# Flamingo layer, first stage: V turned by column-tiled matmuls into one block-diagonal bank, and the stage's loop written out

**Profile.** How to read it: one execution, slowest core, us unless ns; L and a number is a source line. 1 busy time by engine, 2 the same in 40 slices (tenths; PEclk the granted TensorE clock), 3 DMA queues, 4 the chain that set the end, 5 groups by cost and what they waited for, 6 DMA issues and landing times.

```text
span 1710.3 us, 31730 instructions
## 1 busy us (share of the span) xinstructions
PE 1523.0 (89%) x12113; PEld 761.4 (45%) x12240; DVE 919.2 (54%) x1868; ACT 780.5 (46%) x1743; POOL 430.5 (25%) x523
## 2 busy tenths in 40 slices
PE   6568888887888888886899999999999999999997
PEld 3334444343434443333344444444444444444443
DVE  2368888787878888676653333322333233333332
ACT  1448888787878887775621121112111121112110
POOL 1165555555555555332210000000000000000000
PEclk9889999999999999897999999999999999999999
DMA  9211111111111100205810000000000000000000
GB/s 350 83 53 39 51 51 51 51 51 51 51 51 51 50 26 27 87 26 186 282 51 25 1 25 25 25 7 18 25 25 25 0 25 25 25 0 25 25 13 13
DMA packets 30553, 88.32 MB, mean 52 GB/s; under 512 B 4592, under 2 KB 5360, under 8 KB 30448
## 3 DMA queue, kind: packets, MB, share of 16 engines
q1 hardware_dynamic: 22672, 65.12, 10.9%
q10 hardware_dynamic: 7776, 21.70, 3.3%
HBM read 67.93 MB, written 18.87 MB: 51 GB/s over the span
## 4 chain that ended last, share of the span: by engine, by line
PE 47%; issue 4%; DVE 1%; DMA 1%; ACT 1%; POOL 0%; POOLq 0%; ACTq 0%; DVEq 0%
PE yb L1284 22%; PE ub L1257 22%; PE tb L1269 2%; PE xbank L1232 1%; PE lb L1296 0%; DMA x_tiles<-in_up_w 0%; DMA inv_up_or_beta<-in_up_w 0%; DMA xT<-in_up_w 0%; DVE up_lo L1156 0%; DVE expert_lo L1156 0%; DVE xT L1143 0%; DVE st L1116 0%; DVE down_lo L1156 0%; ACT up_hi L1068 0%; DVE rw L1171 0%
## 5 line engine op out<-in xcount | busy, mean ns | idle before, releaser
L473 ACT ACTIVATE vbd<-tbank 32x128 f32<-32x128 f32 x1024 | 274.0, 268 | 63.0 <-PE tbank L778 40.1
L1257 PE MATMUL ub<-up_hi,xT 128*128 128x512 bf16 x1008 | 238.9, 380 | 4.3 <-issue 3.5
L1284 PE MATMUL yb<-down_hi,hT 128*128 128x512 bf16 x1006 | 236.6, 380 | 5.5 <-issue 4.7
L1149 DVE COPY hT<-tb 128x1024 bf16<-128x1024 bf16 x80 | 55.3, 691 | 288.5 <-PE tb L1269 288.5
L373 POOL TENSOR_SCALAR kz<-kp,headmask 128x528 f32<-128x528 f32 (+1 forms) x256 | 193.9, 777 | 0.0
L1088 ACT ACTIVATE rl<-ub 128x512 f32<-128x512 f32 x64 | 38.1, 596 | 301.5 <-PE ub L1257 301.5
L1049 POOL TENSOR_TENSOR st<-st,neg_half 128x1 f32<-128x1 f32 x16 | 23.4, 1460 | 586.9 <-DVE st L1121 586.9
L1083 ACT ACTIVATE hf<-ub,rw 128x512 f32<-128x512 f32 x16 | 11.0, 687 | 339.5 <-DVE rw L1171 339.5
L1257 PEld LDWEIGHTS ub<-up_hi,xT 128*128 128x128 bf16 x1024 | 98.8, 98 | 117.7 <-issue 4.6
L1284 PEld LDWEIGHTS yb<-down_hi,hT 128*128 128x128 bf16 x1024 | 98.1, 98 | 114.5 <-issue 5.3
L1257 PE MATMUL ub<-up_lo,xT 128*128 128x512 bf16 x512 | 122.2, 382 | 0.0
(11 more groups left out here) (206 smaller groups left out, 2516.2 us busy)
## 6 DMA issues: line engine op xcount, KB each, us to landing
x_tiles<-in_x SPq DMA_DIRECT2D x16, 512.0 KB, 4.4
ctxa<-in_ctx SPq DMA_DIRECT2D x16, 512.0 KB, 5.3
ctxc<-in_ctx SPq DMA_DIRECT2D x16, 512.0 KB, 3.5
x_scratch<-x3o ACTq DMA_DIRECT2D x16, 512.0 KB, 2.8
x_tiles<-x_scratch SPq DMA_DIRECT2D x16, 512.0 KB, 3.3
out<-x_tiles ACTq DMA_DIRECT2D x16, 512.0 KB, 2.7
fc<-in_fc_w SPq DMA_DIRECT2D x1, 2048.0 KB, 15.2
stage<-in_gate_t SPq DMA_DIRECT2D x1, 2048.0 KB, 24.0
```

The source lines that it names most:

```text
L473: act.activation(vbd[j % 2][k][r, u, :, 0:HD], vwin[r, P * k:P * k + P].rearrange("p (h d) -> p h d", d=HD), ACT.Copy).then_inc(S["vbd_rea ...
L1149: dve.tensor_copy(hT[q][:].rearrange("p a k n -> p (a k n)"), tb[:, q, :]).then_inc(S["hT_copied"], 1)
L1257: ins = pe.matmul(ub[:, (ch + p) % 2, :], xT[p][xa][:, k, :], w[wa][:, k, c0:c0 + HALF], start=(q == 0 and k == 0), stop=(q == 2 and k == ...
L1284: ins = pe.matmul(yb[:, HALF * h:HALF * h + HALF], hT[(ch + p) % 2][:, xa, k, :], w[wa][:, k0 + k, HALF * h:HALF * h + HALF], start=(ch == ...
```

**Timings so far.**

- three runs: 1717.08, 1711.96, 1716.29 us
- span of the profiled execution, first to last instruction: 1710.3 us
- busy over the span: PE, DVE, ACT, POOL: 1523.0, 919.2, 780.5, 430.5 us
- busy from 130 to 400 us: PE, DVE, ACT, POOL: 231.36, 226.09, 233.02, 143.65 us of 270
- first and last copy of a projected V (one a tile): 119.6 and 747.7 us

**Computes.**

```python
x = x + tanh(g_xattn[0]) * xattn0(ctx, ctx, layernorm(x))   # softmax over a 128x128 similarity, per tile
x = x + tanh(g_ffn[0])   * quantised_ffn(layernorm(x))      # int8-like gate, up, down
x = x + tanh(g_xattn[1]) * xattn1(layernorm(x), ctx)
x = x + tanh(g_ffn[1])   * moe(layernorm(x))                # the second stage of the kernel

def xattn1(x, cond):                  # x, cond: 128 channels x 1024 positions per tile, 8 heads of 16 channels
    q, k, v = Wq@x + bq, Wk@cond + bk, Wv@cond + bv
    k, v = pad(k, 8, 7), pad(v, 8, 7)                        # zeros on both sides, after the bias
    dots[h, t, w] = sum_d q[h, d, t] * k[h, d, t + w] / 4    # window of 16 positions
    attn = softmax(dots, over w)
    o[h, d, t] = sum_w attn[h, t, w] * v[h, d, t + w]
    return Wo@o + bo
```

**Modification.** V is no longer projected as a whole tile. The context is loaded into a padded tile (two buffers), and for each half block k four matmuls take 32 padded positions each as weights against wv and write four diagonal blocks of a bank that was cleared once; one copy of 128 x 512 moves the bank, zeros and all, into the block-diagonal operand. The bias of V is put through Wo once, ahead of the loop, into the output bias; at the two padded ends an extra matmul takes it out again. The transposed context comes from the host by DMA, so TensorE's transposes of it and ScalarE's copy are gone. The turned activations of the quantised layer move from the old bank into big0, both in slot 5. The loop of the first stage is written out.

```diff
 def steps(eng, tiles, lag, step):
-    lead = lag + 2
-    for i in range(lead):
-        step(i, i % 2, i // 2)
-    with eng.Fori(lead // 2, tiles // 2 - 1) as turn:
-        for parity in range(2):
-            step(turn * 2 + parity, parity, turn)
-    for i in range(tiles - 2, tiles + lag):
+    for i in range(tiles + lag):
         step(i, i % 2, i // 2)
...
-            tbank = psum("tbank", [P, D], BF16)
-            vwin = tbank[:].bitcast(F32)
+            vbank = psum("vbank", [P, HALF])
+            big0b = big0[:].bitcast(BF16)
...
+                        sp.wait_ge(S["sim_done"], a)
+                        sp.dma_start(ctxT[:], ctx_t[a]).then_inc(ctxT_in, 16)
...
+                def window(n, q, k):                         # ScalarE
+                    act.wait_ge(S["vT_done"], 2 * n + k + 1)
+                    if positive(n - 1):
+                        act.wait_ge(S["pv_done"], n - 1)
+                    act.activation(vbd[q][k][:].rearrange("p u h d -> p (u h) d")[:, :, 0:HD],
+                                   vbank[:].rearrange("p (v d) -> p v d", d=HD), ACT.Copy).then_inc(S["vbd_ready"], 1)
...
-                            for k in range(2):
-                                for u in range(4):
-                                    r = slice(32 * u, 32 * u + 32)
-                                    act.activation(vbd[j % 2][k][r, u, :, 0:HD],
-                                                   vwin[r, P * k:P * k + P].rearrange("p (h d) -> p h d", d=HD),
-                                                   ACT.Copy).then_inc(S["vbd_ready"], 1)
-                        if C and s == 0:
-                            act.wait_ge(S["v_done"], c + 1)
-                            if positive(c):
-                                act.wait_ge(S["vT_done"], c * NB)
-                            act.activation(vp[:, PAD:PAD + D], big0[:], ACT.Identity, bias=bvc[:]) \
-                                .then_inc(S["v_copied"], 1)
+                            window(t * NB + j, j % 2, 0)
                         if C:                                # exp of block s
...
-                            act.activation(ctxT[:].rearrange("p k n -> p (k n)"), big1[:], ACT.Copy) \
-                                .then_inc(S["ctxT_copied"], 1)
+                        if on:
+                            window(t * NB + j, j % 2, 1)
...
-                        if B and s in (4, 5):
-                            n = s - 4
...
+                        if B and s == 5:
+                            for n in range(2):
+                                act.wait_ge(S["qT_done"], 2 * b + n + 1)
...
+                                act.activation(qT[n][:].rearrange("p k n -> p (k n)"), big0b[:, D * n:D * n + D],
+                                               ACT.Copy).then_inc(S["qT_copied"], 1)
...
+                def window(t, j, k):                         # TensorE
+                    n = t * NB + j
+                    src = ctxc[t % 2]
+                    if n == 0 and k == 0:
+                        pe.wait_ge(S["vbank_clear"], 1)
+                    if positive(2 * n + k):
+                        pe.wait_ge(S["vbd_ready"], 2 * n + k)
+                    for u in range(4):
+                        t0 = P * j + SUB * (u + k)
+                        left, right = j + u + k == 0, j == NB - 1 and u + k == 4
+                        dst = vbank[SUB * u:SUB * u + SUB, P * u:P * u + P]
+                        ins = pe.matmul(dst, src[:, t0:t0 + SUB], wv[:], start=True, stop=not (left or right),
+                                        skip_group_check=True)
+                        if left or right:
+                            ins = pe.matmul(dst, padsel[:, int(right), :], nbv[:], start=False, stop=True,
+                                            skip_group_check=True)
+                    ins.then_inc(S["vT_done"], 1)
...
-                            for k in range(2):
-                                ins = pe.transpose(vwin[:, P * k:P * k + P],
-                                                   vp[:, P * j + 32 * k:P * j + 32 * k + P], ident[:])
-                            ins.then_inc(S["vT_done"], 1)
-                        if C and s == 0:
-                            pe.wait_ge(S["gu_read"], min(b, T) if isinstance(b, int) else b)
-                            pe.wait_ge(S["k_copied"], c + 1)
-                            project(big0, wv, ctxc).then_inc(S["v_done"], 1)
+                            window(t, j, 0)
...
-                            transposes(big1, ctxa[p], KD, ident).then_inc(S["ctxT_done"], 1)
...
-                            transposes(tbank, qi, KI, identb).then_inc(S["qiT_done"], 1)
+                            transposes(big0b, qi, KI, identb).then_inc(S["qiT_done"], 1)
+                        if on:
+                            window(t, j, 1)
...
+                            for n in range(2):
+                                pe.wait_ge(S["qx_ready"], 2 * b + n + 1)
+                                transposes(big0b[:, D * n:D * n + D], qx[n], KD, identb).then_inc(S["qT_done"], 1)
```

More of the change, by code:

```diff
@@ L86, in flamingo @@
              inv_inter, wq_t, bq, wk_t, bk, wv_t, bv, wo_t, bo, router_w, up_w, down_w, fc1_w, fc2_w,
-             expert_w, ln_gamma, ln_beta, ident_in, band_in, heads_in, product_dram, x3_dram, out):
+             expert_w, ln_gamma, ln_beta, ident_in, band_in, heads_in, ctx_t, bv_perm, padsel_in, product_dram, x3_dram, out):
     T, _, D = x.shape
@@ L95, in flamingo @@
     KH = D // 2 + WINDOW
-    UV = D + 2 * PAD + 32
+    UC = D + 2 * PAD + 16
     with ExitStack() as outer:
@@ L133, in flamingo @@
             wq, wk, wv, wo = (sb(n, [P, P]) for n in ("wq", "wk", "wv", "wo"))
-            bqc, bkc, bvc, boc = (sb(n, [P, 1]) for n in ("bqc", "bkc", "bvc", "boc"))
+            bqc, bkc, boc = (sb(n, [P, 1]) for n in ("bqc", "bkc", "boc"))
+            bvp = sb("bvp", [P, 2])
+            padsel, nbv = sb("padsel", [P, 2, SUB]), sb("nbv", [P, P])
+            ctxT = sb("ctxT", [P, KD, P])
+            ctxc = [sb(f"ctxc{p}", [P, UC]) for p in range(2)]
             roundc, neg_inv, pos_inv, epsc = (sb(n, [P, 1]) for n in ("roundc", "neg_inv", "pos_inv", "epsc"))
@@ L141, in flamingo @@
             kp = sb("kp", [P, UP])
-            vp = sb("vp", [P, UV])
             with ExitStack() as tmp:
@@ L156, in flamingo @@
                 x_in, ctxa_in = [sem("x_in0"), sem("x_in1")], [sem("ctxa_in0"), sem("ctxa_in1")]
+                ctxT_in, pads_clear, nbv_in, wo_scaled, bo_done = (sem(n) for n in ("ctxT_in", "pads_clear", "nbv_in",
+                                                                                   "wo_scaled", "bo_done"))
                 stage_in = [sem("stage_in0"), sem("stage_in1")]
@@ L166, in flamingo @@
                          (wq[:], wq_t), (wk[:], wk_t), (wv[:], wv_t), (wo[:], wo_t),
-                         (bqc[:], col(bq)), (bkc[:], col(bk)), (bvc[:], col(bv)), (boc[:], col(bo)),
+                         (bqc[:], col(bq)), (bkc[:], col(bk)), (bvp[:], bv_perm), (boc[:], col(bo)),
+                         (padsel[:], padsel_in),
                          (gates[:, 0:2], row(g_xattn)), (gates[:, 2:4], row(g_ffn))]
@@ L177, in _ @@
                     sp.dma_start(ctxa[0][:], ctx_in[0]).then_inc(ctxa_in[0], 16)
+                    sp.dma_start(ctxT[:], ctx_t[0]).then_inc(ctxT_in, 16)
                     for n, (dst, src, w) in enumerate(big):
@@ L191, in _ @@
                     pool.memset(kp[:], 0.0)
-                    pool.memset(vp[:], 0.0)
+                    pool.memset(nbv[:], 0.0).then_inc(pads_clear, 1)
+                    for p in range(2):
+                        pool.memset(ctxc[p][:], 0.0)
                     for p in range(2):
@@ L201, in _ @@
                         act.dma_start(dst, src).then_inc(consts_in, 16)
+                    act.wait_ge(pads_clear, 1)
+                    act.dma_start(nbv[0:1, :], bv.rearrange("(a n) -> a n", a=1)).then_inc(nbv_in, 16)
                     act.wait_ge(consts_in, 16 * len(loads))
@@ L227, in _ @@
                     dve.tensor_scalar(wsu[:], wsu[:], 0.5, None, ALU.mult)
-                    dve.tensor_scalar(wo[:], wo[:], gates[:, 1:2], None, ALU.mult)
-                    dve.tensor_scalar(boc[:], boc[:], gates[:, 1:2], None, ALU.mult)
+                    dve.tensor_scalar(wo[:], wo[:], gates[:, 1:2], None, ALU.mult).then_inc(wo_scaled, 1)
+                    dve.wait_ge(nbv_in, 16)
+                    dve.tensor_scalar(nbv[0:1, :], nbv[0:1, :], -1.0, None, ALU.mult)
+                    dve.wait_ge(bo_done, 1)
+                    dve.scalar_tensor_tensor(boc[:], boc[:], gates[:, 1:2], pbanks[:, 0, 0:1], ALU.mult, ALU.add)
                     dve.tensor_scalar(bqc[:], bqc[:], HD ** -0.5, None, ALU.mult)
@@ L248, in _ @@
                         ins.then_inc(product_done, 1)
+                    pe.wait_ge(wo_scaled, 1)
+                    pe.wait_ge(product_copied, 1)
```

(116 more changed lines are left out.)

**After the run.** New time over old: 1.0113, so slower.

The changed kernel takes 1734.97 us, the median of four runs (1733.74 to 1737.23), against 1716.68 us before in the same session (four runs, 1711.96 to 1718.9). The ratio is 1.0113, with a 95% interval of 1.0094 to 1.0132: 1.1% slower, and outside the predicted range of 1602 to 1688 us.

The account below looks back on a forecast made before the run. ScalarE was taken as the limit before, DVE after. Shorter steps over some 16 steps, loop stall included, give about 65 us, plus 5 us for filling and draining the pipeline: 1646 us, range 1602 to 1688.

Parts of the forecast that it names:

- ScalarE set the pace before: First stage, kernel before: ScalarE limits the 41.9 us step, as TensorE's transposes wait for its V copies, its largest group.
- The new copy at 0.63 us: ScalarE's V copy of 128 x 512: about 0.63 us each, 1.26 us a block, saving 0.88 us a block, 7.0 a step.
- DVE's 36 us with short waits make a step of 37.5 to 38 us: First stage after the change: DVE keeps 36 us a step and becomes the limit; steps fall from 41.9 us.
- The strongest way to the other side: V bank filled twice a block, TensorE waiting: 256 half blocks at 0.5 us cost 128 us, kernel about 1775; slower 0.08.
- TensorE's work about the same: TensorE, first stage: loses V projection (about 2 us) and context transposes; eight small matmuls cost about as much as two transposes.
- The loop's stall at 19 us: First stage's loop: writing it out removes a stall of 4.7 us in each of four turns, 19 us.

**Why the prediction was wrong.**

**The main cause.** The new V bank is one bank and is filled and emptied twice a block of 128 positions, once for each half. TensorE, in its program order, can't fill the second half before ScalarE has copied out the first, and it stood for 110.1 us of the stage before its V matmuls for that reason. With a second V bank, its room taken from another buffer, this wait is 1.6 us and the kernel takes 1627.2 us; with the room taken in the same way but one V bank left it takes 1733.9. The missing bank costs 107 us, its half-clock stretches included. That is more than all the change gives: with the second bank the kernel takes 85 us less than the kernel before in the same session (1712.6).

**ScalarE set the pace before: right as to its V copies.** With them cut from eight to two a block and nothing else changed, the kernel of before with its loop written out went from 1695.8 to 1615.5 us. That it was ScalarE's work, and not the bank that its copies hold, isn't shown: ScalarE was busy for 36.0 of the 40.7 us of a step, and TensorE waited for its V copies, out of a single bank there too, for 43.5 of 400 us, a wait that is gone with two copies. Read in this way, the kernel before already had the trouble that the change doubled.

**The new copy at 0.63 us: right.** It took 0.594 (128 partitions by 512 elements). ScalarE fell from 36.0 to 25.4 us a step, where 27 was forecast.

**DVE's 36 us with short waits make a step of 37.5 to 38 us: this step failed.** DVE's work was right, 35 us a step, and with the bank doubled the sum comes out: 37.0 us a step and 1627.2 us in all, inside the predicted range. But with one bank the waits are not short. TensorE stands 7.1 us a step for the V copies (from 449 to 495 us, six waits), and DVE, busy 35.4 us of 44.4, is left idle for 9.0. Of the 7.1 us, 3.0 fall at one place in the step: there ScalarE's copy of the first half stands in its order behind a rounding that waits 2.78 us for DVE and behind the copy of the normalised tile. The step came to 44.4 us. The sum priced the copies by how long ScalarE works on them; how long the bank is held while TensorE needs it stood only in the rival that follows, and not in the sum.

**The strongest way to the other side: it came true.** The prediction named just this, one V bank filled and emptied twice a block, at 0.5 us for each of 256 half blocks. TensorE's 110.1 us are 0.43 us each. The kernel came out at 1735 us and not at the 1775 of this rival, since the bank cost 107 us and not 128, and the rest of the change gave about 85 and not 70. A slower kernel got a chance of 0.08, and the rows gave no ground for so little: in the kernel before, TensorE's transposes already waited for the V copies out of the shared bank (14.5 us of weight loads in 160 us), with one fill by V a block. Doubling V's fills ought to have counted for more. The Trainium skill, "Perfetto Trace Analysis", section "Matmuls", says that independent groups of matmuls should rotate through different PSUM banks, so that one is emptied while the next is filled; the trace agrees, with 110.2 us of waiting at one bank and 1.6 at two.

**TensorE's work about the same: right in kind, but it runs slower.** With one bank TensorE is busy 36.9 us a step and with two 34.8, for the same instructions. In eleven of twelve steps the 3.0 us wait is followed by 3.4 us at the lower of its two clock levels (granted clock 0.50 to 0.54, mean 0.96 over such a step); with two banks, where its matmuls wait for no engine longer than 1.4 us between 175 and 580 us, it stays at 1.00. After the first 3.0 us wait the clock did not fall, and what decides that is open.

**The loop's stall at 19 us: right, by luck in its two factors.** Written out alone, the kernel gains 17 us. The sum took four turns of 4.7 us; the trace has three stalls of about 6.4 us (steps of 46.9 against 40.5 us). This gain hides the size of the loss: the V part by itself cost about 39 us.

**What to carry to other kernels.**

Here cheaper copies helped only once the buffer between the engines came free in time. For each buffer, count the fills a block, and price each at the copy, the hand-over and whatever stands ahead of the copy in the emptying engine's order; if the filling engine has nothing to do in between, this is idle time on it. With one buffer, a second one was worth 107 us here; moving other work of TensorE between the two fills, with one bank kept, was worth 44 (from 1735.0 to 1691.1). The new V part with its second bank gained 69 us over the old one (1695.8 to 1627.2). So a good rearrangement can look like a loss until its buffer is doubled.

**What the runs showed of the hardware.**

A ScalarE copy of 32 partitions by 128 out of PSUM took 268 ns and one of 128 partitions by 128 took 271: the number of partitions made no difference, so eight copies of a quarter each cost four times what two whole ones do. The passage from one turn of a loop to the next cost about 6.4 us in a pipeline of five engines, and the same code written out ran at a steady 40.7 us a step. An idle stretch of 3.0 us on TensorE was followed by 3.4 us at about half clock in eleven of twelve steps, in which a group of scores took 1.48 us against 0.84; after the first such stretch the clock stayed at 1.00.
